# A linear recurrence in place of its logarithm, 32 bit projections, one normalisation of both output halves, and another order of the pieces

## The diff under test

The forget factor is the exponential of minus the softplus, used as it is; the scan over it takes the larger of the product and `exp(i + log eps)`, with eps as its start, and the result is added to the divisor in one addition on GpSimd. The bias of the forget gate moves from a product on TensorE into the cut on VectorE. The three reduced products of each attention projection become one in plain 32 bit. Both halves of the attention output are evacuated, turned and normalised together. The pieces of a step stand in another order on TensorE, VectorE, ScalarE and GpSimd.

```diff
# GpSimd
-            def cell_forget(g):
-                need(pool, c_m, g + 1)
-                need(pool, c_c, g)
-                nc.gpsimd.tensor_tensor(f_s, cell.M[:, :, 0:T], sp, ALU.add).then_inc(c_fsum, 1)
-                need(pool, c_fsum, g + 1)
-                nc.gpsimd.tensor_tensor(f_s, cell.M[:, :, 1:T + 1], f_s, ALU.subtract).then_inc(c_fa, 1)
+            def cell_divisor(g):
+                need(pool, c_m, g + 1)
+                need(pool, c_n, g + 1)
+                nc.gpsimd.tensor_tensor(cell.N[:, :], cell.N[:, :], cell.M[:, :], ALU.add).then_inc(c_fsum, 1)
...
                 else:
                     sends(s, 0)
                     mask(c, 0)
+                    cell_divisor(gi)
                     sends(s, 1)
                     mask(c, 1)
...
# ScalarE
-                need(act, c_ia, g + 1)
-                nc.scalar.activation(cell.i_s[:, :], cell.i_s[:, :], ACT.Exp, scale=CAP).then_inc(c_is, 1)
+                need(act, c_it, g + 1)
+                need(act, c_m, g)
+                nc.scalar.activation(cell.i_e[:, :], cell.i[:, :], ACT.Exp, bias=cell.log_eps[:, :], scale=CAP).then_inc(c_ie, 1)
+                need(act, c_n, g)
+                need(act, c_iz, g)
+                nc.scalar.activation(cell.i_s[:, :], cell.i[:, :], ACT.Exp, scale=CAP).then_inc(c_is, 1)
...
-                nc.scalar.activation(cell.f_s[:, :], cell.f_s[:, :], ACT.Exp, scale=CAP).then_inc(c_fs, 1)
+                nc.scalar.activation(cell.f_s[:, :], cell.f[:, :], ACT.Exp, scale=-1.0).then_inc(c_fs, 1)
...
-                nc.scalar.copy(OT[:, k], ps_o[:, k]).then_inc(s_ot, 1)
+                nc.scalar.copy(OT[:, :, :], ps_o[:, :, :]).then_inc(s_ot, 1)
...
# VectorE
-                nc.vector.tensor_scalar(cell.f[:, :], ps_r[:, :], SOFTPLUS_CUT / CAP, None, ALU.min).then_inc(c_cut, 1)
+                nc.vector.tensor_scalar(cell.f[:, :], ps_r[:, :], cell.b_col[:, GF:GF + 1], FORGET_CUT, ALU.add, ALU.min).then_inc(c_cut, 1)
...
-                nc.vector.scalar_tensor_tensor(out=cell.sp[:, :], in0=cell.f[:, :], scalar=1.0 / CAP,
-                                               in1=ps_r[:, :], op0=ALU.mult, op1=ALU.max).then_inc(c_sp, 1)
...
-                    last = nc.vector.tensor_tensor_scan(cell.M[:, b, 1:T + 1], cell.sp[:, b * T:(b + 1) * T],
-                                                        cell.i[:, b * T:(b + 1) * T], 0.0, ALU.add, ALU.min)
+                    last = nc.vector.tensor_tensor_scan(cell.M[:, q], cell.f_s[:, q], cell.i_e[:, q], N_EPS, ALU.mult, ALU.max)
...
-            def cell_input(g):
-                nc.vector.tensor_tensor(cell.i_s[:, :].rearrange("p (b t) -> p b t", b=2), cell.M[:, :, 1:T + 1],
-                                        cell.i[:, :].rearrange("p (b t) -> p b t", b=2), ALU.subtract).then_inc(c_ia, 1)
...
-                nc.vector.reciprocal(rec[:, :, :, :], o[:, :, :, :, HD]).then_inc(s_rec, 1)
-                for i in range(2):
-                    last = nc.vector.tensor_tensor(attn[:, b.of(NA), :, k, i], o[:, :, :, i, 0:HD],
-                                                   rec[:, :, :, i].unsqueeze(3).to_broadcast([P, 2, NJ, HD]), ALU.mult)
+                nc.vector.reciprocal(rec[:, :, :], o[:, :, :, HD]).then_inc(s_rec, 1)
+                nc.vector.tensor_tensor(attn[:, b.of(NA)].rearrange("p (m i r) -> p m i r", i=2, r=HD), o[:, :, :, 0:HD],
+                                        rec[:, :, :].unsqueeze(3).to_broadcast([P, 4 * NJ, 2, HD]), ALU.mult).then_inc(s_att, 1)
...
-                nc.vector.tensor_tensor(xt_lo[:, :], ps_x[:, 1, 0:T], xt_hi[:, :].bitcast(fp32), ALU.subtract).then_inc(s_xlo, 1)
...
# TensorE
-                nc.tensor.matmul(ps_r[:, :], cell.bf_w[:, :], cell.ones_r[:, :], start=True, stop=False)
                 gate(GF, ps_r[:, :])
...
                 for i in range(2):
-                    nc.tensor.matmul(out, w_lo[:, w], xt_hi[:, :], start=True, stop=False)
-                    nc.tensor.matmul(out, w_hi[:, w], xt_lo[:, :], start=False, stop=False)
-                    last = nc.tensor.matmul(out, w_hi[:, w], xt_hi[:, :], start=False, stop=True)
+                    last = nc.tensor.matmul(ps_x[:, 1, i * T:(i + 1) * T], w_p[:, i * D:(i + 1) * D], xt[:, :], start=True, stop=True)
...
                 for t in range(2):
-                    nc.tensor.matmul(out, xt_hi[:, x], w_lo[:, 2 * D:], start=True, stop=False)
-                    nc.tensor.matmul(out, xt_lo[:, x], w_hi[:, 2 * D:], start=False, stop=False)
-                    last = nc.tensor.matmul(out, xt_hi[:, x], w_hi[:, 2 * D:], start=False, stop=True)
+                    last = nc.tensor.matmul(ps_x[:, 1, t * P:(t + 1) * P], xt[:, t * P:(t + 1) * P], w_p[:, 2 * D:], start=True, stop=True)
...
-            def o_rows(c, k):
+            def o_rows(p, s):
+                need(pe, s_r, p)
+                need(pe, s_L, p - 2)
+                need(pe, s_ot, p + 1)
                 for t in range(2):
-                    last = nc.tensor.transpose(ps_x[:, OB[k], t * P:(t + 1) * P], OT[:, k, t * P:(t + 1) * P], ident[:, :])
+                    for k in range(2):
+                        last = nc.tensor.transpose(ps_x[:, 0, (2 * t + k) * P:(2 * t + k + 1) * P], OT[:, k, t * P:(t + 1) * P], ident[:, :])
```

More of the change, by code:

```diff
@@ L3 @@
 from contextlib import ExitStack
+import math
 fp32 = mybir.dt.float32
@@ L20 @@
 CAP = 10.0
-SOFTPLUS_CUT = 30.0
+FORGET_CUT = 43.5
 class Count:
@@ L143, in cell_memory @@
         cell.z = sb("a_z", [P, 512])
-        cell.M = sb("a_M", [P, 2, T + 1])
+        cell.M = sb("a_M", [P, 512])
         cell.i_s = sb("a_i_s", [P, 512])
+        cell.i_e = sb("a_i_e", [P, 512])
         cell.f_s = sb("a_f_s", [P, 512])
@@ L225, in sem @@
             return ctx.enter_context(nc.semaphore(name))
-        with nc.sbuf_tensor("a_w_f", [P, 4 * D], fp32) as cell_w_f, nc.sbuf_tensor("a_ones_f", [33, 512], fp32) as ones_rows, \
+        with nc.sbuf_tensor("a_w_f", [P, 4 * D], fp32) as cell_w_f, \
                 nc.sbuf_tensor("b_w_f", [P, 3 * D], fp32) as w_f:
@@ L231, in layers @@
         OT = sb("b_OT", [P, 2, T])
[L232 to L234 removed]
+        attn = sb("b_attn", [P, NA, T])
+        w_p = sb("b_w_p", [P, 3 * D])
         wo = sb("b_wo", [P, D])
@@ L634, in step @@
                 c, d = s - 4, s - 6
-                gh = group(s, 2)
+                gi = group(s, 3)
                 if s.base % 2:
@@ L641, in step @@
                     mask(c, 1)
-                    cell_forget(gh)
                     rows(d)
+                    mask(c, 2)
                     sends(s, 3)
-                    mask(c, 2)
                     mask(c, 3)
@@ L649, in step @@
                     mask(c, 0)
+                    cell_divisor(gi)
                     sends(s, 1)
                     mask(c, 1)
+                    mask(c, 2)
                     sends(s, 2)
-                    mask(c, 2)
+                    mask(c, 3)
                     rows(d)
-                    mask(c, 3)
                     sends(s, 3)
@@ L670, in _ @@
         def _(act):
-            act.wait_ge(c_load, 96)
-            act.wait_ge(c_prep, 6)
+            act.wait_ge(c_load, 64)
+            act.wait_ge(c_prep, 4)
             nc.scalar.copy(cell.w_hi[:, :], cell_w_f[:, :]).then_inc(c_whi, 1)
@@ L722, in cell_tanh @@
                 need(act, c_g, 4 * g + 2)
-                need(act, c_ia, g)
-                nc.scalar.activation(cell.i[:, :], ps_s[:, 0], ACT.Tanh, bias=cell.bias_i[:, :], scale=-1.0 / CAP).then_inc(c_it, 1)
+                need(act, c_ie, g)
+                nc.scalar.activation(cell.i[:, :], ps_s[:, 0], ACT.Tanh, bias=cell.bias_i[:, :], scale=1.0 / CAP).then_inc(c_it, 1)
                 need(act, c_g, 4 * g + 3)
@@ L747, in cell_inverse @@
                     return
-                need(act, c_n, g + 1)
-                nc.scalar.activation(cell.N[:, :], cell.N[:, :], ACT.Ln, bias=cell.eps_n[:, :]).then_inc(c_nln, 1)
+                need(act, c_fsum, g + 1)
+                nc.scalar.activation(cell.N[:, :], cell.N[:, :], ACT.Ln).then_inc(c_nln, 1)
                 need(act, c_nln, g + 1)
@@ L877, in step @@
                     exp(c, 0)
+                    evac_o(p)
                     exp(c, 1)
-                    evac_o(p, 1)
+                    rows_high(a)
+                    cell_rms(gj)
                     exp(c, 2)
+                    root_out(q)
                     exp(c, 3)
-                    cell_rms(gj)
-                    root_out(q)
                     exp(c, 4)
+                    columns_high(a)
+                    exp(c, 5)
                     hidden(r)
-                    rows_high(a)
-                    exp(c, 5)
+                    cell_input(gh)
                     maxima_row(b1)
@@ L890, in step @@
                     exp(c, 6)
-                    cell_input(gh)
+                    exp(c, 7)
+                    cell_root(ge)
+                    root_in(n)
                     logits(r)
```

(184 more changed lines are left out.)

195 lines of the change are left out of this document (43 added, 152 removed).

## What the kernel has to compute

```python
# layer 1: x has shape (32, 256, 128)
pre = layernorm(x) @ W + b
i_pre, f_pre, o_pre, z = split(pre, 4)
i_gate = 10 * tanh((i_pre + input_bias) / 10)
f_gate = -softplus(f_pre)
def step(c, n, m):                       # over the 256 positions; c, n, m start at 0
    m_next = max(f_t + m, i_t)
    i_s, f_s = exp(i_t - m_next), exp(f_t + m - m_next)
    c = f_s * c + i_s * tanh(z_t)
    n = f_s * n + i_s
    h = sigmoid(o_t) * c / (n + 1e-6)
x = x + h / sqrt(mean(h ** 2) + 1e-8) * scale
# layer 2: xn = layernorm(x)
q, k, v = split(xn @ w_qkv, 3)           # 16 heads of 8
o = softmax(causal(q @ k.T / sqrt(8))) @ v @ w_o
h = layernorm(xn + o) * g1 + b1          # then a router picks 2 of 8 experts for each row
x = x + layernorm(h + moe(h)) * g2 + b2
```

## Where the time went without the edit

| what | value |
|---|---|
| median of 3 runs | 1101.75 us (1096.83 to 1102.07) |
| the profiled execution | 1108.55 us, span 1106.8 us |
| granted TensorE clock, mean | 0.924 |
| busy share TensorE, VectorE, ScalarE, GpSimd | 85%, 80%, 65%, 56% |
| recurrent layer and attention | about 0 to 700 us of the span |
| VectorE L1276, once a batch element, 200 to 600 us | x19 |
| TensorE L1453 (forget bias), 200 to 600 us | x9, mean 493 ns |

### Its profile

One profiled execution on the slowest core, in us unless ns is written; L12 is line 12 of the kernel. 1 busy time (PEld: TensorE's weight loads), 2 busy tenths in 40 slices (PEclk: granted clock), 3 DMA queues, 4 the chain that ended last, 5 costly groups with the idle time before them and its releaser, 6 DMA issues. The chain is left out here.

```text
span 1106.8 us, 27563 instructions
## 1 busy us (share of the span) xinstructions
PE 939.7 (85%) x7616; PEld 740.7 (67%) x7663; DVE 888.6 (80%) x2502; ACT 723.1 (65%) x1811; POOL 615.1 (56%) x797
## 2 busy tenths in 40 slices
PE   1457999998998998998999989871499999998674
PEld 1246677776776775776766757641499999998621
DVE  4567899999999999999999976757477777776368
ACT  2764878786786786785777654552366777775446
POOL 7211345435666666666758676687166666665500
PEclk9657999999998999998999998985699999999889
DMA  1024544353353353354344453324333333332096
GB/s 52 1 76 105 139 113 112 80 136 89 96 143 94 95 144 95 107 141 98 87 120 116 116 140 104 102 61 112 95 95 99 95 95 91 93 93 67 17 257 197
DMA packets 138088, 115.26 MB, mean 104 GB/s; under 512 B 18402, under 2 KB 126568, under 8 KB 137972
## 3 DMA queue, kind: packets, MB, share of 16 engines
q1 hardware_dynamic: 120884, 92.76, 32.9%
q0 software_dynamic: 8640, 16.93, 4.9%
q10 hardware_dynamic: 8448, 4.20, 1.3%
HBM read 61.12 MB, written 52.58 MB: 103 GB/s over the span
## 5 line engine op out<-in xcount | busy, mean ns | idle before, releaser
L595 POOL TENSOR_SCALAR_AFFINE_SELECT b_PT<-b_PT 128x256 f32<-128x256 f32 (+1 forms) x384 | 193.5, 519 | 185.9 <-ACT b_PT L776 181.4
L1125 DVE TENSOR_REDUCE b_m_neg<-b_ps_m 128x2 f32<-128x512 f32 (+1 forms) x384 | 257.7, 678 | 45.2 <-PE b_ps_m L1542 30.6
L776 ACT ACTIVATE b_PT<-b_ps_s 128x512 f32<-128x512 f32 x384 | 221.6, 601 | 52.5 <-PE b_ps_s L1518 27.3
L1872 POOL DMA_INDIRECT results<-e_Y,e_X x142 | 159.8, 1125 | 110.0 <-issue 74.6
L1900 ACT ACTIVATE e_h<-e_ps,e_w 128x256 f32<-128x256 f32 x284 | 111.6, 474 | 77.4 <-PE e_ps L1973 72.0
L630 POOL DMA_INDIRECT slots<-c_pay,b_pos x128 | 127.6, 997 | 38.3 <-issue 28.7
L1980 PE MATMUL e_ps_y<-e_w,e_h 128*128 128x128 f32 x1136 | 140.8, 278 | 3.1 <-ACT e_h L1900 3.1
L1980 PEld LDWEIGHTS e_ps_y<-e_w,e_h 128*128 128x128 f32 x1136 | 134.8, 195 | 3.3 <-ACT e_h L1900 3.3
L1521 PE MATMUL b_ps_s<-c_QK 128*128 128x512 f32 x256 | 115.3, 453 | 14.4 <-ACT b_PT L776 12.5
L1542 PE MATMUL b_ps_m<-c_QK 128*128 128x256 f32 x512 | 120.2, 324 | 0.0
L1535 PE MATMUL b_ps_m<-c_QK 128*128 128x128 f32 x512 | 101.1, 323 | 6.6 <-DMA c_QK<-qk_scr 4.1
(11 more groups left out here) (240 smaller groups left out, 2399.7 us busy)
## 6 DMA issues: line engine op xcount, KB each, us to landing
c_QK<-qk_scr SPq DMA_DIRECT2D x128, 192.0 KB
qk_scr<-b_qk_hi SPq DMA_DIRECT2D x64, 256.0 KB
e_X<-slots SPq DMA_DIRECT2D x71, 130.0 KB
qk_scr<-b_qk_lo SPq DMA_DIRECT2D x32, 256.0 KB
f_G<-results SPq DMA_DIRECT2D x32, 256.0 KB, 3.9
a_X<-in_L_attn_x_dram SPq DMA_DIRECT2D x16, 256.0 KB
x<-a_X SPq DMA_DIRECT2D x16, 256.0 KB
b_X<-x SPq DMA_DIRECT2D x32, 128.0 KB
```

Of the source, the lines that this page charges most:

```text
L595: nc.gpsimd.affine_select(out=tri, in_=tri, compare_op=ALU.is_ge, fill=0.0, base=0, pattern=[[0, tri.shape[1]], [1, P]], channel_multiplie ...
L776: nc.scalar.activation(PT[:, g % 2, q % 3], ps_s[:, q % 2], ACT.Exp, scale=HD ** -0.5).then_inc(s_e, 1)
L1125: nc.vector.tensor_reduce(out, scores, AX.X, ALU.max, negate=True).then_inc(s_red, 1)
L1872: nc.gpsimd.indirect_dma_start(dram["results"][:, :], bass.IndirectOffsetOnAxis(X[:, j.of(NB_X), u, D:D + 1].bitcast(u32), 0), Y[:, n, u, ...
```

## On the chip

New time over old: 0.9588, so faster.

The changed kernel takes 1055.55 us (median of 4 runs, 1052.93 to 1060.96) against 1101.88 us before (now the median of four runs too): the ratio is 0.9588, 95% interval 0.9546 to 0.9630, so 46 us faster.

What follows compares the result with a forecast made beforehand. VectorE was taken to bound the kernel, TensorE close behind and binding next; 1.3 us a step over 31 steps is 40 us, preparation adds about 2, so 1101.75 - 42 gives 1060 us, range 1032 to 1088.

Steps and rivals of the forecast that it cites:

- the steady part: The 31 steps of the attention pipeline: each loses 1.3 us, together 40 us.
- the start: The preparation ahead of the pipeline: being shorter, it adds about 2 us to the saving.
- about 2.2 us a step: VectorE's saving per step: 1.0 from the linear recurrence, 0.4 from the 32 bit projections, 0.8 from the normalisation.
- the two normalisations in one: On VectorE, four products and two reciprocals a step become one product and one reciprocal: an estimated 0.8 us saved.
- The sum: Whole kernel: 40 us from the steps and 2 us from preparation, 1101.75 - 42 gives 1060 us.
- TensorE as the next bound: In the step, VectorE would allow 18.4 us, but TensorE with its weight switches binds first, near 19.1 us.
- the way to end slower: In the new order, an in-order queue meets its operand 2 us late in each of 32 steps: 1124 us; slower, chance 0.05.
- The step length: An attention step goes from 20.6 us to near 19.1 us, stated as a loss of 1.3 us.
- TensorE was to get 0.2 to 0.3 us a step less: Projections and forget bias product on TensorE: together an estimated 0.2 to 0.3 us a step saved.
- The 32 bit projections: Low half of the transposed rows leaves VectorE, 414 ns a step; on TensorE, query and key products 0.92 against 0.85 us.
- the 0.92 estimated: TensorE's query and key projections: a 256 column round in 32 bit takes 0.46 us, two make 0.92.
- The shorter preparation: Work ahead of the attention steps: being shorter, it adds about 2 us to the saving.

## Review

### Why the forecast held, and which of its steps failed

The forecast was 1060 us, and 1055.55 us was measured. That the total came so near is in part luck, as its two terms were off in opposite directions: the steady part was to bring 40 us and brought 33.0, and the start was to bring 2 us and brought 14.2. (The steady part is read from the residual, an operation that VectorE does once a step, from its first to its last of 32; all such readings are of profiled executions.)

**VectorE bounds the old kernel, and the change takes about 2.2 us a step from it: right as to the amount, only in part as to the bound.** By the busy time over the count of reductions it went from 19.7 to 17.5 us a step in the middle of the pipeline (200 to 600 us), 2.2 us. The parts differ a little: the two normalisations in one saved 0.59 us, not the 0.8 us estimated, and operations that the change left alone became shorter on average (the product into H from 1017 to 772 ns, the scans into N from 818 to 691 ns). With about the same load put back on VectorE by additions that nothing uses, in the new order (19.6 us a step), the kernel took 1096.99 us, and the 31 steps took 603 us, as before the change. But less work alone did little: with the lighter operations in the old order VectorE had 33.3 us less to do over the 31 steps (508.2 us busy in place of 541.5), and they became only 10.5 us shorter.

**The new order was taken for a risk alone, and this is the step that failed.** The sum took the whole saving of the steady part from lighter operations, with TensorE as the next bound, and the order came in only as the way to end slower. Measured, the lighter operations in the old order took 1089.54 us: 31 steps fell from 602.8 to 592.3 us. Only with the new order did they fall to 569.8 us, another 22.5. On VectorE's side that is about half less waiting and half shorter operations: its idle time in the 31 steps fell by 11.4 us and its busy time by 11.1, for the same operations. Two things are seen in the traces. In the old order VectorE and TensorE waited for each other longer over two score buffers (32.0 and 19.4 us in 200 to 600 us, against 25.6 and 12.0 with the new order). And VectorE's products of two tiles fell on GpSimd's additions: the product into H took 1397 ns on average, against 772 with the new order. How much each of the two is worth by itself was not tested. The main cause of the measured outcome is thus a pair: 2.2 us a step less on VectorE, and an order on the engines that makes use of it. Neither brings the 33 us of the steady part alone: the order with VectorE's load put back brings 0, the operations with the old order 10.5, and of these a part may be the granted clock (0.97 over the steady part before, 0.99 then, 0.98 in the changed kernel).

**The step length: 19.1 us was forecast as TensorE's bound, 1.3 us a step saved; measured 1.06 us.** In the middle a step now takes 400 / 20.9 = 19.1 us, as said, from 400 / 19.3 = 20.7. The forecast had 20.6 us for the step before, so by its own numbers the saving was 1.5 us, not 1.3, and 19.1 itself was put without working. Steps at both ends, where the pipeline fills and drains, gain less than those in the middle, and over all 31 the gain was 33.0 us, not 40. TensorE was to get 0.2 to 0.3 us a step less; its busy time fell from 379.80 / 19.3 = 19.7 to 384.01 / 20.9 = 18.4 us, but that is no measure of its work, as matmul records overlap: with the same operations in the old order it was 374.06 / 19.6 = 19.1. That TensorE alone binds wasn't shown: an estimated 14 us of score products added to it cost 11 us by the medians and 3 us by the profiles, while VectorE costs about half of what is added to it (96 additions of about 0.88 us, some 84 us, for 41 us). Both seem near their limit in the changed kernel.

**The 32 bit projections were priced as 0.41 us of VectorE and about even on TensorE; they were worth more.** With three reduced products put back the kernel took 1080.66 us, 25.1 us more: the first residual came 5.5 us later, and the 31 steps took 14.2 us more. TensorE's two products took 0.68 us, not the 0.92 estimated from four narrow products that share the array, and less than the 0.85 us of the six reduced ones. And with the three products TensorE stood 11.7 us in 400 for the low half of the rows, a wait that the changed kernel doesn't have. That the place of VectorE's operation in its queue costs more than its length of 0.41 us is a reading of this wait; the run doesn't separate the two.

**The shorter preparation was put at 2 us; it brought about 6, and the start as a whole 14.** The first residual moved from 147.0 to 132.8 us. With the forget bias's preparation put back (two row loads, and behind them five small operations on VectorE of up to 3.5 us each), the first matmul went from 15.6 back to 21.7 us, the first residual came 6.3 us later, and the kernel took 1064.95 us, 9.4 us more. The rest of the 14 us belongs to the projections (5.5 us later with three products, their weights' low half included) and to the order (6.5 us later with the old one); these three overlap and don't add.

**The way to end slower, a queue that meets its operand late, did not occur in the change, but does occur.** GpSimd waited 1.4 us in 400 for the divisor's operand. With VectorE's order alone put back, TensorE stood 15.1 us in 400 for the normed rows and the kernel took 1095.81 us.

### What to carry to other kernels

Where two engines at 95% pass buffers back and forth, less work on one of them is only room; whether the step becomes shorter depends on the order in the queues, so forecast the two together and test each without the other. An order also sets which operations of two engines run at the same time, and so how long they take: compare the durations of untouched operations. Count work per step, not busy share: here VectorE lost 11% of its work a step and 4% of its busy time in the stretch. Read the part before the first overlap by itself, in microseconds of the first matmul.

### What the runs showed of the hardware

Additions of 128x512 on VectorE, all alike and from and to SBUF (the memory on the chip in which the tiles lie), took 667 ns at least, 749 in the middle and 1649 at most in the run that added them. In the changed kernel a 128x64 product of the router took 1.32 us where its neighbours take 0.2 to 0.4:

```profile
311.13 0.15 DVE L1121 TENSOR_TENSOR b_gap<-b_top 128x8 f32<-128x8 f32 x1
311.24 1.32 DVE L1123 TENSOR_TENSOR b_C<-b_C,b_rev 128x64 f32<-128x64 f32 x1
312.59 0.22 DVE L1125 TENSOR_REDUCE b_best<-b_C 128x8 f32<-128x64 f32 x1
```

At the same time on GpSimd:

```profile
311.21 1.27 POOL L589 TENSOR_TENSOR c_pay<-b_H,b_b 128x512 f32<-128x512 f32 x1
```

The GpSimd addition ends at 312.48 us and VectorE's small product at 312.56: it takes as long as the addition that began just before it. The Trainium skill ("SBUF — State Buffer", section "SBUF: two separate sides") says that a VectorE operation with two SBUF inputs and a GpSimd operation that reads SBUF take the port pair that they share in turn, as "an exclusive lock, not a bandwidth split". This trace agrees, with 1.32 us for an operation of 0.2. The same is seen with the lighter operations in the old order. VectorE's product into H and GpSimd's addition, first VectorE:

```profile
396.84 1.30 DVE L1047 TENSOR_TENSOR a_H<-a_C,a_N 128x512 f32<-128x512 f32 x1
```

```profile
396.31 1.28 POOL L589 TENSOR_TENSOR c_pay<-b_H,b_b 128x512 f32<-128x512 f32 x1
```

The addition ends at 397.59 us and the product at 398.14, 0.55 us behind it; in the changed kernel, where none of these products met an addition between 200 and 600 us, seven of ten took 672 to 682 ns. That GpSimd has one addition less per group isn't what shortens them, as it has one less in this old order too and the product took 1397 ns on average; what counts is which operations meet.

The slow small operations at the start end together with GpSimd too. With the forget bias's preparation put back, VectorE's cast of 33x128 ran from 12.58 to 16.07 us (3.49 us) and GpSimd's filling of a 128x4096 tile from 12.15 to 16.00; the scaling of 33x128 before it ended at 11.24 us (2.70 us long), an earlier such filling at 11.10. That the fillings hold these operations up was not tested.
